# Reordered first and last steps, paired last projections, and a second FFN half that begins in tiles of 128 tokens

### What does this kernel compute?

```python
x = x + attention(layernorm(x), ctx, ctx, Wq, bq, Wk, bk, Wv, bv, Wo, bo)   # x (8, 256, 256), ctx (8, 120, 256)
#   scores = q k^T, masked above the diagonal; softmax(scores / 8) @ v; @ Wo + bo
x = x + ffn(layernorm(x))
#   fq(t, c) = clip(round(t / s), -128, 127) * s,  s = sigmoid(c) * max|t| / 127   (max over the WHOLE tensor)
#   gate, up = fq(x) @ wq_gate^T, fq(x) @ wq_up^T  (704 wide);  out = fq(silu(gate) * up) @ wq_down^T
#   each row of a weight has its own scale max|w| / 127
```

### What was edited?

Prologue: the bias transposition moves ahead of the context transposition, the dummy matmuls go from 8 and 12 to 13 and 11, the low part of the first Wk chunk moves from GpSimd to VectorE and that of the first Wq chunk from VectorE to GpSimd, and GpSimd waits for the first normalised rows before it begins. Early steps: statistics are taken by halves over two steps, layer norms come one step later, Wq chunk 1 is split earlier, Wk chunk 3 is split on GpSimd in step -1, the two small clip loads go to ScalarE's queue. The broadcast of w_down's scales moves out of step 25 to behind the last projections, with its copy on ScalarE. Last steps: VectorE makes q_lo of slot 31 ahead of a division, TensorE the scores of slot 31 ahead of a transposition, and the second split of slot 31 goes from GpSimd to ScalarE and VectorE. The last four projections are finished two tiles at a time. In the second FFN half the first six tiles are rounded and the first four clipped one by one, and GpSimd adds six of eight residuals, not five.

```diff
-POOL_SUMS = 2 * CH - 3
+POOL_SUMS = 2 * CH - 2
-BY_VECTOR = (0, 2)
-WARM = (8, 12)
+BY_VECTOR = (0, 4, 5)
+TILED = 4
+WARM = (13, 11)
...
-        XHI_STEPS = {1: (1, 0), 2: (1, 1), 8: (2, 0), 9: (2, 1), 14: (3, 0), 15: (3, 1)}
-        W_STEPS = {-5: (("Wk", 0), ("Wv", 0), ("Wq", 0)), -2: (("Wq", 1),), -1: (("Wv", 2),), 0: (("Wq", 2),),
-                   1: (("Wk", 3), ("Wv", 3)), 2: (("Wq", 3),)}
-        LOW_STEPS = {-1: ("Wq", 1), 0: ("Wv", 2), 1: ("Wq", 2), 2: ("Wv", 3), 3: ("Wq", 3)}
+        XHI_STEPS = {2: (1, 0), 3: (1, 1), 10: (2, 0), 11: (2, 1), 14: (3, 0), 15: (3, 1)}
+        W_STEPS = {-5: (("Wk", 0), ("Wv", 0), ("Wq", 0)), -4: (("Wq", 1),), -1: (("Wv", 2),), 0: (("Wq", 2),),
+                   1: (("Wv", 3),), 2: (("Wq", 3),)}
+        LOW_STEPS = {-2: ("Wq", 1), 0: ("Wv", 2), 1: ("Wq", 2), 2: ("Wv", 3), 3: ("Wq", 3)}
...
-        STATS_STEPS = {-1: 1, 5: 2, 11: 3}
-        LN1_STEPS = {0: (1, 0), 1: (1, 1), 7: (2, 0), 8: (2, 1), 13: (3, 0), 14: (3, 1)}
+        STATS_STEPS = {-1: (1, 0), 0: (1, 1), 7: (2, 0), 8: (2, 1), 11: (3, 0), 12: (3, 1)}
+        LN1_STEPS = {1: (1, 0), 2: (1, 1), 9: (2, 0), 10: (2, 1), 13: (3, 0), 14: (3, 1)}
...
             first_rstd(0)
-            wk_low(0)
+            pool.wait_ge(ln_done, 1)
+            first_query_low()
             weight_split("Wk", 1, 1, wk_lo)
             weight_split("Wv", 1, 2, wv_pool)
             weight_split("Wk", 2, 3, wk_lo)
-            pool.dma_start(clips[:, 0:1], clip_x.rearrange("(a n) -> a n", a=1)).then_inc(clip_in, 16)
-            pool.dma_start(clips[:, 1:2], clip_down.rearrange("(a n) -> a n", a=1)).then_inc(clip_in, 16)
...
-                    for hd in range(2):
+                    for hd in range(1 if g + 1 == NSLOT - 1 else 2):
                         split(g + 1, hd)
-                if g == 1:
-                    wk_low(3)
+                if g == -1:
+                    weight_split("Wk", 3, 4, wk_lo)
...
-            pool.wait_ge(xq_done, 2)
+            pool.wait_ge(xq_done, 3)
...
+            def last_high():
+                n, hd = NSLOT - 1, 1
+                act.wait_ge(exp_done[hd], n + 1)
+                act.wait_ge(pT_in[n % 2][hd], n_turned(n - 2))
+                nc.scalar.activation(prob16[:, n % 2, hd, 0, :, 0:SK], prob[:, n % 2, hd], ACT.Copy).then_inc(last_split_hi, 1)
...
             nc.scalar.activation(clip_exp[:, :], clips[:, :], ACT.Silu)
+            act.wait_ge(wds_psum, 1)
+            nc.scalar.activation(wd_scale_all[:, :], O_bank[:, 0:DM], ACT.Copy).then_inc(wds_done, 1)
...
             first_stats(0, TP)
-            aux(0)
-            first_normalise()
-            weight_low("Wv", 0, wv_lo)
-            aux(1, banks[3])
             dve.wait_ge(bias_cols, 1)
...
+            aux(0)
+            first_normalise()
+            weight_low("Wk", 0, wk_first_lo)
+            weight_low("Wv", 0, wv_lo)
+            aux(1, banks[3])
             aux(2, banks[4])
-            weight_low("Wq", 0, wq_lo)
...
+            def last_low():
+                n, hd = NSLOT - 1, 1
+                dve.wait_ge(last_split_hi, 1)
+                nc.vector.tensor_tensor(prob16[:, n % 2, hd, 1, :, 0:SK], prob[:, n % 2, hd], prob16[:, n % 2, hd, 0, :, 0:SK],
+                                        ALU.subtract).then_inc(last_split_lo, 1)
...
+                if g == NSLOT - 3:
+                    queries(g + 2)
                 if live(g - 1):
                     divide(g - 1)
                 if live(g - 2) and g != NSLOT - 1:
                     transposed_outputs(g - 2)
-                if live(g + 2):
+                if live(g + 2) and g != NSLOT - 3:
                     queries(g + 2)
...
+            by_vector(BY_VECTOR[0])
+            dve.wait_ge(hv_done, 1)
+            clipped(first_tile(hq, 0), hq_done)
+            for t in range(1, TILED):
+                dve.wait_ge(hr_done, t)
+                clipped(first_tile(hq, t), hq_done)
+                if t < len(BY_VECTOR):
+                    by_vector(BY_VECTOR[t])
+            dve.wait_ge(wds_done, 1)
+            for g in range(2, 2 * CH):
...
+            def last_out(half, i):
 
                 slot = HALF + i
...
-                for t in range(TP):
+                for t in (2 * half, 2 * half + 1):
...
                 if live(g + 1):
                     scores(g + 1)
+                if g == NSLOT - 2:
+                    transposed_outputs(g - 2)
                 if live(g + 2):
                     queries(g + 2)
...
-            for i in range(1, HALF):
-                last_out_slot(i)
+            for half, i in ((0, 2), (1, 0), (1, 1), (0, 3), (1, 2), (1, 3)):
+                last_out(half, i)
+            down_scales()
```

More of the change, by code:

```diff
@@ L184, in build @@
         ident_done, consts_done, swap_done = sem("ident_done"), sem("consts_done"), sem("swap_done")
-        wk_scaled, w_hi, wq_lo, wk_lo, wv_lo, wo_hi, wo_lo = (
-            sem("wk_scaled"), sem("w_hi"), sem("wq_lo"), sem("wk_lo"), sem("wv_lo"), sem("wo_hi"), sem("wo_lo"))
+        wq_scaled, w_hi, wq_lo, wk_lo, wv_lo, wo_hi, wo_lo = (
+            sem("wq_scaled"), sem("w_hi"), sem("wq_lo"), sem("wk_lo"), sem("wv_lo"), sem("wo_hi"), sem("wo_lo"))
+        wk_first_lo, wq_first_lo = sem("wk_first_lo"), sem("wq_first_lo")
         pool_hi, pool_scaled, wv_pool = sem("pool_hi"), sem("pool_scaled"), sem("wv_pool")
@@ L208, in build @@
         split_lo = [sem("split_lo0"), sem("split_lo1")]
+        last_split_hi, last_split_lo = sem("last_split_hi"), sem("last_split_lo")
         pT_in = [[sem(f"pT_in{ring}{hd}") for hd in range(2)] for ring in range(2)]
@@ L224, in build @@
         xqT_in = [sem(f"xqT_in{c}") for c in range(2, CH)]
-        hv_done, h_first = sem("hv_done"), sem("h_first")
+        hv_done = sem("hv_done")
         down_done, y_done, res_done, res_late = sem("down_done"), sem("y_done"), sem("res_done"), sem("res_late")
@@ L281, in build @@
         WT_STEPS = {26: (0,), 28: (1,), 30: (2,), 31: (3,)}
-        WDS_STEP = 25
         CTX_STEPS = {0: 1, 5: 2, 12: 3}
         C_STEPS = {2: 1, 10: 2, 17: 3}
-        XHI_STEPS = {1: (1, 0), 2: (1, 1), 8: (2, 0), 9: (2, 1), 14: (3, 0), 15: (3, 1)}
-        XLO_STEPS = {2: (1, 0), 3: (1, 1), 9: (2, 0), 10: (2, 1), 15: (3, 0), 16: (3, 1)}
-        W_STEPS = {-5: (("Wk", 0), ("Wv", 0), ("Wq", 0)), -2: (("Wq", 1),), -1: (("Wv", 2),), 0: (("Wq", 2),),
-                   1: (("Wk", 3), ("Wv", 3)), 2: (("Wq", 3),)}
-        LOW_STEPS = {-1: ("Wq", 1), 0: ("Wv", 2), 1: ("Wq", 2), 2: ("Wv", 3), 3: ("Wq", 3)}
+        XHI_STEPS = {2: (1, 0), 3: (1, 1), 10: (2, 0), 11: (2, 1), 14: (3, 0), 15: (3, 1)}
+        XLO_STEPS = {3: (1, 0), 4: (1, 1), 11: (2, 0), 12: (2, 1), 15: (3, 0), 16: (3, 1)}
+        W_STEPS = {-5: (("Wk", 0), ("Wv", 0), ("Wq", 0)), -4: (("Wq", 1),), -1: (("Wv", 2),), 0: (("Wq", 2),),
+                   1: (("Wv", 3),), 2: (("Wq", 3),)}
+        LOW_STEPS = {-2: ("Wq", 1), 0: ("Wv", 2), 1: ("Wq", 2), 2: ("Wv", 3), 3: ("Wq", 3)}
         WO_STEPS = {3: 0, 6: 1}
@@ L389, in turn_probabilities @@
             def turn_probabilities(n, hd):
-                sp.wait_ge(split_lo[hd], n + 1)
+                if n == NSLOT - 1 and hd == 1:
+                    sp.wait_ge(last_split_lo, 1)
+                else:
+                    sp.wait_ge(split_lo[hd], n + 1)
                 if n >= 2:
@@ L520, in add_bias, with first_query_low @@
                                         ALU.add).then_inc(xb_done, 1)
[L522 to L530, removed]
+            def first_query_low():
+                cols = slice(0, WC)
+                pool.wait_ge(w_hi, hi_count("Wq", 0))
+                nc.gpsimd.tensor_scalar(Wstage["Wq"][:, :, cols], Wstage["Wq"][:, :, cols], WSCALE, 0.0,
+                                        ALU.mult, ALU.add).then_inc(wq_scaled, 1)
+                pool.wait_ge(wq_scaled, 1)
+                nc.gpsimd.tensor_tensor(W16["Wq"][1][:, :, cols], Wstage["Wq"][:, :, cols], W16["Wq"][0][:, :, cols],
+                                        ALU.subtract).then_inc(wq_first_lo, 1)
             def weight_split(name, c, nth, done):
@@ L569, in step @@
                 if live(g + 1):
-                    for hd in range(2):
+                    for hd in range(1 if g + 1 == NSLOT - 1 else 2):
                         split(g + 1, hd)
-                if (g - 1) in STATS_STEPS:
-                    first_rstd(STATS_STEPS[g - 1])
-                if g == 1:
-                    wk_low(3)
+                if g == -1:
+                    weight_split("Wk", 3, 4, wk_lo)
+                if STATS_STEPS.get(g - 1, (0, 0))[1]:
+                    first_rstd(STATS_STEPS[g - 1][0])
                 if g in LN1_STEPS:
@@ L632, in _ @@
             act.dma_start(bo_row[:, :], bo.rearrange("(a n) -> a n", a=1)).then_inc(bo_in, 16)
+            act.dma_start(clips[:, 0:1], clip_x.rearrange("(a n) -> a n", a=1)).then_inc(clip_in, 16)
```

(88 more changed lines are left out.)

### Where does the old version spend its time?

How to read it: one execution, slowest core, us unless ns; L and a number is a source line. 1 busy time by engine, 2 the same in 40 slices (tenths; PEclk the granted TensorE clock), 3 DMA queues, 4 the chain that set the end, 5 groups by cost and what they waited for, 6 DMA issues and landing times.

```text
span 277.8 us, 8003 instructions
## 1 busy us (share of the span) xinstructions
PE 254.5 (92%) x3058; PEld 190.1 (68%) x3060; DVE 231.3 (83%) x462; ACT 190.9 (69%) x513; POOL 206.1 (74%) x253
## 2 busy tenths in 40 slices
PE   4986989889999999999999999999998978998792
PEld 4754766667888778888877888887777833443481
DVE  4857799888987899888899899788895776899896
ACT  2457799849778768886867776888882306995580
POOL 5886999977987879999896588987659026666091
PEclk9999799999999999999999999999999999999999
DMA  7974556998687994989786847548697100300035
GB/s 218 345 229 81 113 125 138 140 232 100 155 165 148 147 188 87 155 166 128 116 116 60 116 95 79 78 92 151 97 159 107 28 2 18 58 1 2 0 113 189
DMA packets 95491, 32.90 MB, mean 118 GB/s; under 512 B 84613, under 2 KB 95198, under 8 KB 95454
## 3 DMA queue, kind: packets, MB, share of 16 engines
q1 hardware_dynamic: 95340, 32.39, 62.8%
q10 hardware_dynamic: 50, 0.01, 0.0%
q0 software_dynamic: 64, 0.00, 0.0%
HBM read 9.45 MB, written 2.10 MB: 42 GB/s over the span
## 4 chain that ended last, share of the span: by engine, by line
PE 55%; DVE 21%; POOL 10%; DMA 5%; ACT 4%; issue 3%; ACTq 1%; SPq 0%; POOLq 0%; DVEq 0%
PE high L1134 24%; PE low L1134 10%; PE pv L1134 6%; PE low L1198 5%; DVE peaks L1081 4%; POOL prob L564 4%; PE low L1251 4%; DMA probT<-prob 3%; POOL prob L561 3%; DVE h L1087 2%; DVE y L1101 2%; PE low L1186 2%; DVE hq L1051 2%; DMA ctx_sb<-in_ctx 2%; ACT prob L668 1%
## 5 line engine op out<-in xcount | busy, mean ns | idle before, releaser
L564 POOL TENSOR_TENSOR prob<-prob 128x480 f16<-128x480 f32 x64 | 70.9, 1107 | 5.3
L668 ACT ACTIVATE prob<-low,exp_bias 128x120 f32<-128x120 f32 x256 | 71.2, 361 | 2.2 <-ACT exp_bias L662 0.2
L561 POOL TENSOR_SCALAR prob<-prob 128x480 f16<-128x480 f32 x64 | 40.4, 631 | 24.5 <-ACT prob L668 23.8
L857 DVE TENSOR_REDUCE low<-low 128x4 f32<-128x480 f32 x64 | 39.1, 657 | 13.5 <-PE low L1198 13.4
L1134 PE MATMUL high<-xT,Wq_hi 128*128 128x512 f16 x128 | 38.4, 382 | 0.3 <-DVE Wq_lo L831 0.3
L1134 PE MATMUL pv<-v_hi,probT 120*128 120x65 f16 x512 | 29.0, 193 | 2.0 <-DMA probT<-prob 1.7
L1134 PEld LDWEIGHTS pv<-v_hi,probT 120*128 120x128 f16 x512 | 26.7, 97 | 6.0 <-DMA probT<-prob 1.9
L1134 PE MATMUL low<-Wo_hi,oT_hi 128*128 128x256 f16 x108 | 29.5, 273 | 0.0
L1134 PE MATMUL low<-Wo_hi,oT_lo 128*128 128x256 f16 x108 | 29.4, 272 | 0.0
L1134 PE MATMUL low<-Wo_lo,oT_hi 128*128 128x256 f16 x108 | 29.4, 272 | 0.0
L683 ACT ACTIVATE k_hi<-high,bk_sb 128x240 f16<-128x240 f32 x32 | 14.8, 463 | 21.1 <-PE high L1134 21.0
(11 more groups left out here) (199 smaller groups left out, 735.2 us busy)
## 6 DMA issues: line engine op xcount, KB each, us to landing
x_sb<-in_x SPq DMA_DIRECT2D x4, 512.0 KB, 3.7
out<-y SPq DMA_DIRECT2D x8, 256.0 KB, 2.1
Wk_stage<-in_L_xattn_Wk SPq DMA_DIRECT2D x4, 256.0 KB, 5.9
Wv_stage<-in_L_xattn_Wv SPq DMA_DIRECT2D x4, 256.0 KB, 6.1
Wq_stage<-in_L_xattn_Wq SPq DMA_DIRECT2D x4, 256.0 KB, 6.5
Wo_f<-in_L_xattn_Wo SPq DMA_DIRECT2D x1, 1024.0 KB, 9.6
probT<-prob SPq DMA_TRANSPOSE x64, 3.2
ctx_sb<-in_ctx SPq DMA_DIRECT2D x4, 240.0 KB, 3.8
```

What stands on the lines that cost most here:

```text
L561: nc.gpsimd.tensor_scalar(prob16[:, ring, hd, 0, :, 0:SK], prob[:, ring, hd], 1.0, 0.0, ALU.mult, ALU.add).then_inc(split_hi[hd], 1)
L564: nc.gpsimd.tensor_tensor(prob16[:, ring, hd, 1, :, 0:SK], prob[:, ring, hd], prob16[:, ring, hd, 0, :, 0:SK], ALU.subtract).then_inc(spli ...
L668: last = nc.scalar.activation(prob[:, ring, hd, u], S_bank[hd][:, u * SK:(u + 1) * SK], ACT.Exp, bias=exp_bias[:, ring, hd, u:u + 1], scal ...
L857: nc.vector.tensor_reduce(S_bank[hd][:, 4 * SK:4 * SK + 4], S_bank[hd][:, 0:4 * SK].rearrange("p (u k) -> p u k", u=4), X, ALU.max).then_i ...
```

### How fast was the old version?

| | before |
|---|---|
| time, median of 3 runs (lowest to highest) | 280.44 us (279.36 to 280.71) |
| the profiled execution: its time / its span | 280.0 us / 277.8 us |
| TensorE busy / VectorE / ScalarE / GpSimd | 254.5 / 231.3 / 190.9 / 206.1 us |
| chain that ended last | PE 55%, DVE 21%, POOL 10%, DMA 5%, ACT 4%, issue 3% |
| start of the scores of slots 0, 1, 2, 3, 8 | 18.0, 23.9, 29.4, 35.3, 66.0 us |
| one step in the middle of the attention | 6.04 us |
| twelve projection matmuls in it | 1.31 us |
| last attention work to first gate matmul | 214.8 to 233.2 us |
| second FFN half (from the scale of h) | 259.8 to 277.8 us |

### Did it help?

Run time went up by 1.6%.

The changed kernel takes 284.42 us (median of 4 runs, 283.44 to 285.54) where the kernel before takes 279.9 us beside it (279.35 to 280.71). The ratio is 1.016 with a 95% interval of 1.0107 to 1.0214: it is slower by 1.6%, where 275.2 us had been forecast. The profiled execution took 283.44 us, with a span of 281.3 us.

The account below looks back on a forecast made before the run. TensorE was taken to set the pace from slot 8, VectorE and GpSimd the first eight steps, VectorE the end and second FFN half. Gains of 5.9 less 0.7, about 5.2 us, gave 275.2 us, range 272.5 to 278.2.

Parts of the forecast that it names:

- The prologue: Ahead of the first steps: four rows of tiles normalised with GpSimd waiting, about 1.4 us instead of 2.68; 1.3 us gained.
- Step -1: Early step: half the statistics and all of Wq leave VectorE's work ahead of the maxima; 1.6 us gained.
- GpSimd's and the DMA engines' work: A little later: GpSimd loses about 1.8 us of Wk work, but DMA engines are at 0.96; 0.9 us counted.
- the three early terms: Gains ahead of slot 8: prologue 1.3 us, step -1 1.6 us, GpSimd's Wk work 0.9 us.
- The way to the other side: Near-full DMA engines give back gains before slot 8, Wk work and contention cost more: 281.5 us; slower by over 0.5%: 0.03.
- The scale broadcast out of step 25: The step with the scale broadcast took 6.53 us between like rows, not 6.04; 0.5 us gained.
- q_lo of slot 31 ahead of the division: Last steps: making q_lo first delays VectorE's next maxima; a cost of about 0.4 us.
- The last split: Split on ScalarE and VectorE near the end: gains nothing, since ScalarE reaches it late.
- pairing the projections: Last projections: the first sum starts six matmuls earlier; 0.65 us gained, by 1.31 us for twelve.
- GpSimd's later rounding of x: GpSimd starts later on the rounding of x; a possible cost of 0.3 us.
- The second FFN half: One residual sum of 0.69 us leaves VectorE, with a little less waiting of TensorE; 0.9 us gained.

### Why was the prediction wrong?

The forecast was 275.2 us and the kernel took 284.42. The main cause of the slowdown is the later layer norms and transpositions of x: put one step later, the second transposition for the second pair of batches reaches the DMA queue at 55.0 us, behind a 384 KB load of gate weights, and lands at 60.2 us, where TensorE was ready for its queries at 56.3. TensorE stands for 4.0 us, its granted clock falls, and the next 4.1 us run at 0.50, the 1.2 GHz level. The step from slot 7 to slot 8 takes 12.54 us where it took 6.69. Three runs frame it: with only those steps put back the changed kernel takes 278.2 us; with only those steps moved in the kernel before, that one takes 285.28 us in place of 279.56; and with the steps late as changed but the load issued one step later, behind the transposition, the changed kernel takes 278.37 us. So the stall needs both the late step and the load ahead of it in the queue.

- *The prologue gives 1.3 us, since VectorE normalises without GpSimd beside it.* Right in mechanism, short in size: the four tiles took 1.37 us in place of 2.68, and the scores of slot 0 start 1.75 us earlier. The Trainium skill, "SBUF — State Buffer", section "SBUF: two separate sides", says that the two engines share a pair of ports, held by one of them for a whole instruction; with GpSimd kept out the trace agrees.
- *Step -1 loses 1.6 us of statistics and Wq work.* As a gain it came, and more: from slot 0 to slot 2 the changed kernel gains another 2.06 us. Part of this is the clock, for which the forecast had no term: the kernel before waits 2.01 us there and then runs at 0.50 from 28 to 31 us, the changed one waits 0.78 us and stays at 1.00. But this is the step that failed. Half the statistics left the step, and with them the norm, the two parts and the transposition of the same rows were one step later. The forecast counted only what left VectorE's list and not when the last of that chain is needed, by the queries of slot 8. That term stood at nothing, and it was 5.85 us.
- *GpSimd's and the DMA engines' work gives 0.9 us more.* Wrong: the lead was 3.81 us at slot 2, 3.95 at slot 3 and 3.69 at slot 7, so nothing was gained behind slot 3. That the three early terms add up to 3.8 us, next to the 3.69 measured ahead of the stall, is luck.
- *The way to the other side: the DMA engines, near full from 46 us on, deliver the transposed probabilities no earlier, 281.5 us.* The right place, the wrong transfer. It was the transposition of x that came late, by its step and its place in the queue; with the load behind it it took 3.12 us in place of 5.20 and the kernel 278.37 us. Full DMA engines were not enough: with the norms put back their share was 1.08 in the same stretch and TensorE did not wait for them. The Trainium skill, "DMA: Bandwidth & Descriptors", section "Queues, rings and completion order", says that each DMA engine takes a queue's descriptors in the order of the ring. The run with the load moved fits that, as the load had been issued 0.62 us ahead and was the one thing moved; whether its order or its bytes stretched the transfer is not shown. And the forecast had no term for the clock. The Trainium skill, "TensorE: Matmul & The Clock Gate", section "HAM oscillation — how this bites in real kernels", tells of a kernel whose waits for DMAs each let the clock drop; here the stages agree, 0.79 in the wait of 4.0 us and 0.50 behind it, and 1.00 throughout where the wait was 1.3 us.
- *The scale broadcast out of step 25 gives 0.5 us.* Right: 6.04 us in place of 6.53.
- *q_lo of slot 31 ahead of the division costs 0.4 us.* Right: its scores start 1.07 us earlier relative to slot 30, and its maxima 0.44 us later.
- *The last split gains nothing, pairing the projections gives 0.65 us.* The split lost 0.38 us: from the maxima to the last division 10.18 us in place of 9.80, as VectorE's part of it starts at 213.00 us, after ScalarE's other work. From the division to the first sum it is 4.54 in place of 5.02, so 0.48 of the 0.65 us came, and after the split's loss 0.10 of it was left. Both are read from the traces, no run isolated them.
- *GpSimd's later rounding of x may cost 0.3 us.* Right mechanism, mis-sized: 1.08 us between the scale of x and the scale of h (32.50 us in place of 31.42), gone in the trace with that wait alone put back (31.42).
- *The second FFN half gives 0.9 us.* Wrong: 17.95 us in place of 18.04. TensorE waits 0.3 us in place of 0.9 for the clipped h, but the sixth sum on GpSimd runs beside VectorE's first one, which takes 1.55 us where it took 0.98; VectorE's two sums take 2.24 us and its three took 2.36. This is read from the trace, no run isolated it.

In the two profiled executions the differences add up to the span: -3.69 us up to the scores of slot 7, +5.85 by the stall, +0.50 at the third pair of batches, -0.49 by the scale broadcast, +0.44 by q_lo of slot 31, -0.10 by the last split and the paired projections, +1.08 by the rounding of x and -0.09 in the second FFN half make +3.5 us. The third term is the same fault once more: the transpositions for the third pair came about two steps later, TensorE waited 0.2 us for one of them, and the scores of slot 16 came 0.50 us late; with the norms put back this loss is gone (2.48 us ahead at slot 8, 2.46 at slot 16).

Without the stall the rest of the change is worth 1.2 to 1.4 us, not 5: the changed kernel takes 278.2 us with the norms put back and 278.37 with the load moved, the kernel before 279.56, and only the first of these two differences is clear of its interval. The first is no clean sum of the other terms, as the norms in their old steps cost it part of its start: its lead over the kernel before fell from 3.96 us at slot 3 to 2.24 at slot 7, through two short waits and a stretch at the clock of 0.50. That is read from its trace, and no run has both the early start and an undisturbed slot 8.

### What carries over to other kernels?

Work moved to a later step drags all that follows from it: find the first consumer and its date, and the place in the transfer queue where the last link will be issued, before counting what the move saves. The first consumer can be far off: here a norm moved from step 1 to step 2, and its first consumer, the queries of slot 8, stands in step 6. A wait of TensorE can cost more than its length, since the matmuls behind it may run at the lower clock; so one that shrinks may be worth more than it shrinks by. Look for such a stretch in the kernel before too, as a change can gain by removing it. And an engine lent for a small sum at the end can slow the one it was meant to relieve.

### What did the runs show of the hardware?

- The same DMA transposition took 3.12 us from its issue to its landing with a 384 KB load issued only after it had landed, and 5.20 us with the load issued 0.62 us ahead of it; in the kernel before with only the norms late it took 5.28 us. With no load ahead it took 4.5 us in two other kernels, so the load is not all that sets it.
- Behind a wait of 4.0 us TensorE's clock was 0.50 for all of the next 4.1 us; after a wait of 1.3 us in the same place it was granted 1.00. Elsewhere a wait of 2.01 us, and two of 0.57 and 0.94 us with four matmuls between, were also followed by 0.50, for about three microseconds each.
- VectorE normalised four 128x256 tiles in 1.37 us with GpSimd idle and in 2.68 us beside it; GpSimd's scaling of 128x512 elements took 1.59 us beside VectorE's weight splits, and 0.62 us in the kernel before, beside VectorE's normalising.
